# Scan phase of a five-layer network: the 4-tap convolution moved from VectorE to TensorE, the small operations of two norms from VectorE to ScalarE

## The diff under test

- The convolution's taps are multiplied into the input projection's weights once, before the phase (`wcx`); each group of 128 channels then is six matmuls over shifted tokens instead of two, and `conv_dve` with its twelve VectorE operations a block is gone. ScalarE applies bias and SiLU straight from PSUM.
- The additions of eps and the `-mean * rstd` of both norms (128x4 operations) go from VectorE to ScalarE.
- GpSimd multiplies by C in four steps instead of six, VectorE in 20 instead of 18. The decays of those four steps go to a buffer in SBUF (`spare`) and are written one step earlier.
- ScalarE loads one table for Exp and Ln by hand after the SiLU and Tanh functions. Places of other work in the step order shift on all engines; the z projection runs a block ahead for two of three groups.

```diff
-ON_POOL = (3, 7, 11, 15, 19, 23)
-GCN_AT = {11: 2, 14: 2, 15: 2, 16: 1, 17: 2, 18: 2, 19: 2, 20: 2, 21: 2, 22: 1, 23: 1}
+ON_POOL = (5, 8, 13, 16)
+SPARE = (5, 8, 13, 16)
+GCN_AT = {13: 1, 14: 2, 15: 3, 16: 3, 17: 1, 18: 1, 20: 1, 21: 1, 22: 3, 23: 3}
...
+        def conv_in(pe, i, j, f):
+            if f == 0:
+                pe.wait_ge(xnT_kept.sem, xnT_kept.at(i))
             elif f == 2:
-                pe.wait_ge(z_kept.sem, z_kept.at(i - 1))
-            bank, c = (7, DI + f * P) if z else (5 + f, f * P)
-            nc.tensor.matmul(ps[:, bank, :], win[0][:, c:c + P], xnT[j][0:P, 0, :, TAPS // 2:TAPS // 2 + SEQ],
+                pe.wait_ge(gt_kept.sem, gt_kept.at(i - 2))
+            for n in range(CTAPS):
+                nc.tensor.matmul(ps[:, 5 + f, :], wcx[:, n, f * P:(f + 1) * P], xnT[j][0:P, 0, :, n:n + SEQ],
+                                 start=(n == 0), stop=False)
+            for n in range(0, CTAPS, 2):
+                last = nc.tensor.matmul(ps[:, 5 + f, :], wcx[:, CTAPS + n // 2, f * P:(f + 1) * P],
+                                        xnT[j][0:P, 1, :, n:n + SEQ], start=False, stop=(n == CTAPS - 2))
+            last.then_inc(in_ready.sem, 1)
...
-                    if k == 7:
-                        in_proj(pe, i + 1, 1 - j, 0)
-                        in_proj(pe, i + 1, 1 - j, 1)
+                    if k == 6:
+                        conv_in(pe, i + 1, 1 - j, 0)
                     if k == 8:
-                        in_proj(pe, i + 1, 1 - j, 2)
+                        conv_in(pe, i + 1, 1 - j, 1)
+                    if k == 9:
+                        conv_in(pe, i + 1, 1 - j, 2)
...
+        def nb_c_act(act, i, j):
+            act.wait_ge(rs_c.sem, rs_c.at(i))
+            nc.scalar.activation(nrsC, rsC[j][:, 1, :], ACT.Copy, scale=-1.0).then_inc(nrs_c.sem, 1)
+            act.wait_ge(nrs_c.sem, nrs_c.at(i))
+            for t in range(TPB):
+                last = nc.scalar.activation(nbC[:, t:t + 1], mvC[:, t, 0:1], ACT.Identity, scale=nrsC[:, t:t + 1])
+            last.then_inc(nb_c.sem, 1)
...
         def xm_silu_act(act, i, j):
-            act.wait_ge(conv_ch.sem, conv_ch.at(i))
-            nc.scalar.activation(xm[j], xm[j], ACT.Silu).then_inc(xm_silu.sem, 1)
+            act.wait_ge(mo_ready.sem, mo_ready.at(i - 2))
+            for f in range(DT3):
+                act.wait_ge(in_ready.sem, in_ready.at(i, f + 1))
+                nc.scalar.activation(xm[j][:, f, :], ps[:, 5 + f, :], ACT.Silu, bias=cb[:, f:f + 1])\
+                    .then_inc(xm_silu.sem, 1)
...
         def body_act(act, i, j, front=True, back=True):
             for k in range(STEPS):
+                ahead = k + DA_AHEAD
+                if ahead < STEPS:
+                    if ahead not in SPARE:
+                        decay(act, i, ahead)
+                    if ahead + 1 in SPARE:
+                        decay(act, i, ahead + 1)
+                elif front:
+                    decay(act, i + 1, ahead - STEPS)
...
                 if k == 11:
+                    z_silu_act(act, i)
+                    if back:
+                        tanh_act(act, i - 1)
                     if front:
                         xm_silu_act(act, i + 1, 1 - j)
-                    if back:
-                        tanh_act(act, i - 1)
-                    z_silu_act(act, i)
-                    if back:
-                        half_act(act, i - 1)
+                    exp_ln_table(act)
...
-            V.tensor_scalar(pvC[:, 0, :], mvC[:, :, 1], EPS, None, ALU.add)
-            V.tensor_scalar(pvC[:, 1, :], mvC[:, :, 1], 1.0 + EPS, EPS * EPS, ALU.mult, ALU.add)\
-                .then_inc(pv_c.sem, 1)
...
-            V.scalar_tensor_tensor(out=nbC, in0=mvC[:, :, 0], scalar=-1.0, in1=rsC[j][:, 1, :],
-                                   op0=ALU.mult, op1=ALU.mult).then_inc(nb_c.sem, 1)
-
-        def conv_dve(dve, i, j, f):
...
+            V.tensor_tensor(wcx[:, 0:CTAPS, :], wcx[:, 0:CTAPS, :], cwb, ALU.mult)
+            V.tensor_tensor(wcx[0:LOW, CTAPS:, :], wcx[0:LOW, CTAPS:, :], cwb[0:LOW, 0::2, :], ALU.mult)
+            V.tensor_tensor(wcx[LOW:P, CTAPS:, :], wcx[LOW:P, CTAPS:, :], cwb[LOW:P, 1::2, :], ALU.mult)
```

More of the change, by code:

```diff
@@ L80, in pool_steps, with decay_home, decay_before @@
     return sum(n in ON_POOL for n in range(k + 1))
+def decay_home(k):
+    return 4 if k in SPARE else 2 * (sum(n not in SPARE for n in range(k)) % 2)
+def decay_before(k):
+    n = (k - 1) % STEPS
+    while decay_home(n) != decay_home(k):
+        n = (n - 1) % STEPS
+    return n
+assert (STEPS - len(SPARE)) % 2 == 0 and set(SPARE) <= set(ON_POOL)
 def nth(steps, name):
@@ L298, in build @@
         flat = lambda v: v.rearrange("p a b -> p (a b)")
-        n2w, n2b = (carve(P, D) for _ in range(2))
+        n2w, n2b = wo[:, :], lnbrow[:, :]
         zero4 = carve(P, 4)
-        half = carve(P, 1)
-        sp1 = carve(P, DT3, BT)
-        up_ = carve(P, DT3, BT)
+        half, eps1, eps2 = (carve(P, 1) for _ in range(3))
+        nrsC, nrsO = carve(P, TPB), carve(P, TPB)
+        front_rows = carve(P, 2 * DT3, BT)
+        sp1 = front_rows[:, 0:DT3, :]
+        gate = front_rows[0:KP, 2:4, :]
+        spare = front_rows[:, 4:6, :]
+        u_row = lambda f: front_rows[:, (4, 5, 3)[f], :]
+        cwb = front_rows.rearrange("p a b -> p (a b)")[:, 0:CTAPS * DI].rearrange("p (a b) -> p a b", a=CTAPS)
         zs = carve(P, DT3, BT)
@@ L544, in store @@
             sp.sem_inc(s_alone, 1)
-            for src, dst, ready in ((sp1, dts, None), (up_, us, u_kept)):
+            for src, dst, ready in ((sp1[:, f, :], dts, None), (u_row(f), us, u_kept)):
                 if ready is not None:
@@ L598, in _ @@
                     shift(sp, 2 * q + j, q, j)
-            sp.dma_start(win[0], d["win"][0:P, :]).then_inc(s_wc, 16)
-            sp.dma_start(win[1], d["win"][P:D, :]).then_inc(s_wc, 16)
+            sp.dma_start(wz[0], d["win"][0:P, DI:2 * DI]).then_inc(s_wc, 16)
+            sp.dma_start(wz[1], d["win"][P:D, DI:2 * DI]).then_inc(s_wc, 16)
+            for n in range(CTAPS):
+                sp.dma_start(wcx[:, n, :], d["win"][0:P, 0:DI]).then_inc(s_wc, 16)
+            for n in range(CTAPS // 2):
+                sp.dma_start(wcx[0:LOW, CTAPS + n, :], d["win"][P:D, 0:DI]).then_inc(s_wc, 16)
+                sp.dma_start(wcx[LOW:P, CTAPS + n, :], d["win"][P:D, 0:DI]).then_inc(s_wc, 16)
+            for f in range(DT3):
+                sp.dma_start(cws[:, f * P:(f + 1) * P].rearrange("n p -> p n"), d["vc_ch"][:, f * CTAPS:(f + 1) * CTAPS],
+                             allow_slow_non_contiguous=True).then_inc(s_wc, 16)
             sp.dma_start(vc[:, 38:42], d["norm1"]).then_inc(s_wc, 16)
@@ L627, in _ @@
             sp.sem_inc(s_alone, 1)
+            sp.wait_ge(s_wc, 16 * 44)
+            sp.sem_inc(s_alone, 1)
+            sp.dma_start(cwb.rearrange("p a b -> p (a b)"), cws.rearrange("n c -> (n c)").partition_broadcast(P))\
+                .then_inc(s_wc2, 16)
             sp.dma_start(wgcn, d["wgcn"]).then_inc(s_wc2, 16)
@@ L845, in body_gp @@
                     yz_gp(gp, i, j, 0)
-                if back and k == 18:
+                if back and k == 19:
                     root_o(gp, i - 1)
-                if back and k >= 21:
-                    tail_gp(gp, i - 1, k - 21)
+                if back and k == 22:
+                    tail_gp(gp, i - 1, 0)
+                if back and k == 23:
+                    tail_gp(gp, i - 1, 1)
+                    tail_gp(gp, i - 1, 2)
         @block.gpsimd
@@ L1212, in front_pe, with mamba_out, gate_pe @@
             for f in range(DT3):
-                in_proj(pe, i, j, f)
+                conv_in(pe, i, j, f)
             x_proj(pe, i, j)
             dt_proj(pe, i)
[L1217 to L1227, removed]
+            z_proj(pe, i, j, 0)
+            z_proj(pe, i, j, 1)
+        def mamba_out(pe, i, j, m, front=True):
+            if m == 0:
+                pe.wait_ge(yz.sem, yz.at(i))
+                pe.wait_ge(o_kept.sem, o_kept.at(i - 1))
+            if front:
+                pe.wait_ge(z_kept.sem, z_kept.at(i + 1, (1, 3)[m]))
+            for k in range(DT3):
+                last = nc.tensor.matmul(ps[0:KP, 5 + m, :], wmo[:, k, m * KP:(m + 1) * KP], xm[j][:, k, :],
+                                        start=(k == 0), stop=(k == DT3 - 1))
+            last.then_inc(mo_ready.sem, 1)
+        def gate_pe(pe, i, m):
             if m == 0:
@@ L1268, in body_pe @@
                     if k == 0:
-                        gcn(pe, i - 1, 1 - j, GCN_TAIL, GCN_TAIL + 2)
-                    if k == 1:
-                        gcn(pe, i - 1, 1 - j, GCN_TAIL + 2, 2 * CPROD)
+                        gcn(pe, i - 1, 1 - j, GCN_TAIL, 2 * CPROD)
+                    if k == 2:
+                        mamba_out(pe, i - 1, 1 - j, 0)
                     if k == 3:
[L1273 to L1279, removed]
+                        mamba_out(pe, i - 1, 1 - j, 1)
```

(132 more changed lines are left out.)

181 lines of the change are left out of this document (77 added, 104 removed).

## The program it belongs to

```python
def _layernorm(x, w, b):
    mu = jnp.mean(x, axis=-1, keepdims=True)
    var = jnp.var(x, axis=-1, keepdims=True)
    return (x - mu) * lax.rsqrt(var + EPS) * w + b

def _mamba(x, ...):                                   # x: 32 x 256 x 192
    xm, z = jnp.split(x @ m_in_w, 2, axis=-1)         # 384 channels each
    xc = depthwise_causal_conv(xm, m_conv_w) + m_conv_b   # D_CONV = 4 taps
    xm = jax.nn.silu(xc)
    dt, Bm, Cm = jnp.split(xm @ m_xproj_w, [12, 28], axis=-1)
    dt = jax.nn.softplus(dt @ m_dt_w + m_dt_b)
    dA = jnp.exp(dt[..., None] * A)                   # 16 states per channel
    dBx = dt[..., None] * Bm[:, :, None, :] * xm[..., None]
    hs = scan(lambda h, c: c[0] * h + c[1], dA, dBx)  # along the 256 tokens
    y = jnp.einsum('lbdn,bln->bld', hs, Cm) + m_D * xm
    return (y * jax.nn.silu(z)) @ m_out_w

xn = _layernorm(x, norm1_w, norm1_b)
x_gcn = xn @ gcn_w + gcn_b + conv7(xn)
x_mamba = _mamba(xn, ...)
gate = sigmoid(x_gcn @ gate_gcn_w + x_mamba @ gate_mamba_w + biases)
fused = gate * x_gcn + (1.0 - gate) * x_mamba
out = _layernorm(fused @ out_w + out_b + residual, norm2_w, norm2_b)
```

## Baseline

| | |
|---|---|
| time, median of 3 runs | 3512.76 us (3508.86 to 3517.07) |
| profiled execution, its time and its span | 3513.94 us, 3512.1 us |
| busy over the span | PE 81%, DVE 57%, ACT 40%, POOL 57% |
| busy in 100 us of the scan phase (1350 to 1450) | PE 78.88, DVE 85.69, ACT 50.76, POOL 80.14 us, granted PE clock 0.85 |
| scans (L1879) in 1700 to 2300 us | 93 + 30 = 123, so 4.88 us a step and 117.1 us a block of 24 |

### One profiled run, no edit

One profiled execution on the slowest core, in us unless ns is written; L12 is line 12 of the kernel. 1 busy time (PEld: TensorE's weight loads), 2 busy tenths in 40 slices (PEclk: granted clock), 3 DMA queues, 4 the chain that ended last, 5 costly groups with the idle time before them and its releaser, 6 DMA issues. The chain is left out here.

```text
span 3512.1 us, 45024 instructions
## 1 busy us (share of the span) xinstructions
PE 2845.4 (81%) x12060; PEld 1612.5 (46%) x12061; DVE 2009.4 (57%) x3188; ACT 1398.5 (40%) x2445; POOL 1997.7 (57%) x1133
## 2 busy tenths in 40 slices
PE   4679999847877887787878787878766669999998
PEld 3557777611222221222212221222125669999998
DVE  2212332249789878888898888888847721111111
ACT  1212222235555555455545454455423323333332
POOL 5401111137788877887779777877857733333333
PEclk8869999958888888888888888888875589999999
DMA  4300000023213321223213221222213367776675
GB/s 118 94 14 14 13 13 13 10 78 111 94 49 102 102 92 62 98 90 102 84 66 102 93 99 48 98 95 81 76 50 109 103 159 162 162 162 163 163 164 117
DMA packets 182580, 318.20 MB, mean 91 GB/s; under 512 B 29828, under 2 KB 84765, under 8 KB 182278
## 3 DMA queue, kind: packets, MB, share of 16 engines
q1 hardware_dynamic: 153734, 285.28, 26.8%
q0 software_dynamic: 28800, 32.40, 5.0%
HBM read 245.60 MB, written 59.48 MB: 87 GB/s over the span
## 5 line engine op out<-in xcount | busy, mean ns | idle before, releaser
L778 POOL TENSOR_TENSOR arena<-arena 128x1024 f32<-128x1024 f32 x336 | 787.0, 2355 | 150.5 <-PE ps L1260 150.5
L1879 DVE TENSOR_TENSOR_SCAN ps<-ps,arena 128x1024 f32<-128x1024 f32 x288 | 658.5, 2286 | 222.7 <-ACT ps L1464 210.7
L1260 PE MATMUL ps<-arena,fold 128*32 128x512 f32 x1536 | 465.3, 693 | 343.6 <-DVE arena L1870 194.2
L1464 ACT ACTIVATE ps<-arena,nega 128x510 f32<-128x510 f32 x768 | 492.0, 673 | 24.6 <-DVE arena L1879 17.3
L708 POOL DMA_INDIRECT out_dram<-arena x136 | 212.0, 1559 | 466.2 <-DMA out_dram<-arena 233.0
L1205 PE MATMUL ps<-arena,wconv 128*96 128x512 f32 (+1 forms) x704 | 413.7, 706 | 2.1 <-DVE arena L1820 2.1
L959 PE MATMUL ps<-arena 96*128 96x128 f32 x3264 | 388.2, 276 | 0.0
L959 PEld LDWEIGHTS ps<-arena 96*128 96x128 f32 x3264 | 384.0, 193 | 0.0
L1260 PEld LDWEIGHTS ps<-arena,fold 128*32 128x32 f32 x1536 | 61.8, 115 | 676.2 <-issue 403.8
L1885 DVE TENSOR_TENSOR arena<-ps,arena 128x1024 f32<-128x1024 f32 x288 | 352.6, 1224 | 11.0
L1405 ACT ACTIVATE arena<-ps 128x768 f32<-128x768 f32 x136 | 110.2, 810 | 453.9 <-PE ps L959 453.9
(11 more groups left out here) (250 smaller groups left out, 4436.7 us busy)
## 6 DMA issues: line engine op xcount, KB each, us to landing
arena<-w_dram SPq DMA_DIRECT2D x136, 576.0 KB, 4.6
arena<-dt_scratch SPq DMA_DIRECT2D x192, 256.0 KB, 3.0
arena<-u_scratch SPq DMA_DIRECT2D x192, 256.0 KB, 3.5
arena<-bc_scratch SPq DMA_DIRECT2D x120, 256.0 KB, 3.7
arena<-slots_scratch SPq DMA_DIRECT2D x136, 97.0 KB, 3.3
dt_scratch<-arena SPq DMA_DIRECT2D x48, 256.0 KB, 3.6
u_scratch<-arena SPq DMA_DIRECT2D x48, 256.0 KB, 4.1
out_dram<-H SPq DMA_DIRECT2D x16, 384.0 KB, 2.6
```

The costliest lines, as they stand in the source:

```text
L778: nc.gpsimd.tensor_tensor(hb[k % HRING], ub[q % 2], Bb[j][m].unsqueeze(1).broadcast_to([P, 2, BT]), ALU.mult)\
L1260: last = nc.tensor.matmul(ps[r:r + 32, 4, :], fold[:, :], hb[k % HRING][:, s, :], start=(m == 0), stop=(m == GROUPS - 1))
L1464: last = nc.scalar.activation(ps[:, b + s, :].rearrange("p (s t) -> p s t", s=SPB)[:, :, 1:SEQ], dtb[q % 2][:, s, :].rearrange("p (s t) -> ...
L1879: V.tensor_tensor_scan(out=buf if k in ON_POOL else da, data0=da, data1=buf, initial=0.0, op0=ALU.mult, op1=ALU.add).then_inc(scan.sem, 1)
```

## A guess before measuring

VectorE was taken to bound the scan phase: 15.0 us a block off it, less 1.5 for TensorE, times 16 gains 216 us; 3512.8 - 216 + 8 = 3305, lowered to 3290 us for shrinking decay waits, range 3190 to 3420.

## Measured

Run time went up by 1.1%.

The changed kernel takes 3552.64 us (median of 4 runs, 3551.57 to 3556.47) against 3512.1 us before: 1.0111 of the time before, 95% interval 1.0087 to 1.0135. It is slower by about 40 us where 222 us less were forecast. The profiled execution took 3553.67 us, its span is 3551.9 us.

The account below looks back on a forecast made before the run.

Parts of the forecast that it names:

- VectorE sets the pace, so what leaves it is gained: Scan phase: VectorE, busiest at 85.69 us in a hundred, sets the pace; net 15.0 us a block leaves it.
- 1.5 us a block off the gain for TensorE: Scan blocks: TensorE comes close under the new pace and its sums release the buffer ring, costing 1.5 us a block.
- The 7.5 us of work behind it: Twelve more TensorE matmuls a block at 0.62 us busy each, from about 92 to about 100 us a block.
- GpSimd loses two products as well, so it follows: Scan blocks: GpSimd, busy 80.14 us in a hundred, gives up two products and so keeps up with VectorE's faster pace.
- the convolution's 9.1 us a block: VectorE's convolution operations, 3 x (801 + 3 x 747) ns, leave it and free 9.1 us a block.
- the product kept its 1.22 us: VectorE takes on two more products a block at 1.22 us each, 2.4 us together.
- the waits for decays shrank: VectorE's wait for ScalarE's decays, about 15 us a block, was left unchanged in the sum but thought likelier to shrink.
- The 8 us for the new weights: Multiplying the taps into the weights costs 3.7 us once, with its load about 8 us.
- The three 128x4 operations of the norms: Moving them from VectorE to ScalarE frees 4.0, 2.4 and 1.8 us, 8.3 us a block; expected short on ScalarE.
- The strongest other side: TensorE's added 7.5 us a block delays state sums, GpSimd waits for ring buffers, VectorE for GpSimd: about 3630 us; no chance given.

## Afterwards

### Why the prediction was wrong

Main cause: what VectorE saved went into waiting for TensorE. The three operations a block that read TensorE's state sums waited 383 us in the changed kernel and 5.6 us before, which is more than the 185 us of work taken off VectorE and the 171 us less of waits for decays together. TensorE was late there for two reasons of about equal size. One is the twelve matmuls added to each block: with as many left out, the changed kernel took 3424 instead of 3553 us. The other is a new stall of TensorE, at the end of a hand-off from GpSimd through ScalarE: with the two GpSimd operations that fuse the branches moved two steps earlier, it took 3439 us. The two overlap: with both, and the reading operations put back to their old steps, 3371 us. How much of the common part belongs to which can't be told from these runs.

- "VectorE sets the pace, so what leaves it is gained" was the step that failed. It read the engine's busy share (85.69 us in a hundred) and took the next limits to be far enough. TensorE was busy 89.6 us in a block of 113.5 before, and its work sits unevenly: after the change, two thirds of the convolution and all of `dt_proj` (the matmuls of the softplus) stand between the first and the second of the three operations that read its sums. In that third of a block TensorE worked 35.2 us and stood still for 10.0 of the 45.2 us between the ends of the two reads (1958.9 to 2004.0 us), and VectorE worked 26.9. In the other two thirds they are closer, 31.5 against 31.0 and 31.9 against 28.6 us (means of twelve blocks). VectorE can't use its lead, since one PSUM bank holds the sums and must be read before the next third begins.
- "1.5 us a block off the gain for TensorE" was the term mis-sized most. The 7.5 us of work behind it were wrong too: twelve matmuls were priced as twelve rows of the profile, and each is two, so the same price gives 15 us, with which TensorE at about 107 us a block would have stood above the forecast pace of 104. That TensorE's busy time grew by only 6.9 us a block is luck: a row of the convolution took 0.46 instead of 0.62 us, and other groups became shorter (the state sums 446 instead of 465 us, the graph convolution 384 instead of 414) at a granted clock of 0.876 instead of 0.861. With the twelve matmuls left out again TensorE worked 9.5 us a block less and the kernel took 8.0 us a block less: most of it lay on the path.
- The hand-off was not in the sum. The change lays the gate into rows that the softplus writes, and moves the fuse operations from step 12 to 14. ScalarE then waits 8.1 us a block for GpSimd, and TensorE, in order, 5.4 us for ScalarE, ahead of sums that don't depend on any of it. With the fuse operations back at step 12 alone, 113 us came back. That is more than the stall (83 us in all): TensorE's clock also stood at its lower level for 10.2 instead of 17.1 us in the block looked at, and the same rows took it 31 us less in all.
- "GpSimd loses two products as well, so it follows" failed on the way. Its busy time went from 1997.7 to 2017.3 us; it was 1924.3 us with the decays back in PSUM. The decays moved to SBUF give four scans a block two inputs in SBUF; they took 2.69 instead of 2.28 us, and GpSimd's second fuse operation beside one 4.20 instead of 2.35. With the decays back in PSUM the kernel took 3479 instead of 3553 us, and ScalarE's wait for the fuse fell from 8.1 to 2.2 us a block. The Trainium skill has the rule, in "SBUF — State Buffer", section "Who interferes with whom": a VectorE instruction with two SBUF inputs contends with a GpSimd instruction that reads SBUF. The trace agrees: before, with one input in PSUM, the same scans took 2.28 us and no GpSimd product over 2.4 us.
- What held: the convolution's 9.1 us a block left VectorE, the product kept its 1.22 us, and the waits for decays shrank (210.7 to 39.7 us), as thought likelier. The 8 us for the new weights did not show: the first scan begins at 763.3 instead of 762.5 us. The three 128x4 operations of the norms were 3.7, 1.7 and 1.9 us over the phase, 7.3 rather than 8.3 us a block. On ScalarE the seven operations that replace them take 0.2 to 0.3 us each:

```profile
L1555 ACT ACTIVATE arena<-arena 128x1 f32<-128x1 f32 x23 | 4.9, 283 | 0.2
...
L1547 ACT ACTIVATE arena<-arena 128x4 f32<-128x4 f32 x5 | 1.4, 284 | 0.0
```

- The strongest other side was named with the right engine and the wrong link. It had the state sums late, then GpSimd short of ring buffers, then VectorE. In the trace GpSimd waits no more for the sums than before (148.2 against 150.5 us); VectorE waits for them directly, in the operation that reads them, which the change had put before the product instead of a step later. Put back alone this returned 55 us; the rest of the wait showed up at the next two places where VectorE needs what TensorE's queue feeds.
- A good part of the gain was there to be had. With TensorE's work as before the change, the fuse early, the reads at their old steps and the decays in PSUM, the kernel took 3344 us, 0.951 of before: 10.6 us a block for some 15 us of work taken off VectorE. That version leaves out four of six products of the convolution, so it doesn't compute the whole convolution and shows only the size of the gain.

### What to carry to other kernels

Before counting work taken off the busiest engine as gain, go through the places where it must meet another engine, and compare the two engines' work between each pair of meetings: the block costs about the sum of the slower ones, not the slower sum (a reading of these traces; no run measured it by itself). Before pricing a matmul by a row of the profile, count how many rows one makes. In an in-order queue look for an instruction that waits on a long hand-off and stands in front of work that others need; a new buffer overlap can make such a wait. When a buffer moves from PSUM to SBUF, check whether its reader now has two SBUF inputs beside a busy GpSimd.

### What the runs showed of the hardware

- A VectorE scan with both inputs in SBUF, 2.28 us at its shortest, took up to 10.3 us: started 1.1 us after a GpSimd operation, it ended only 2.1 us after the last of four that ran one after the other (2029.29 to 2038.58 us). The Trainium skill, in "SBUF — State Buffer", section "SBUF: two separate sides", says that whichever starts first holds the shared ports for the whole instruction. Here the waiting scan did not get in between consecutive GpSimd instructions, so the hold was four instructions long.
- The Trainium skill, in the same section, lets the lock meet a VectorE instruction with two SBUF inputs, or one in a two-port mode. Of the three 128x4 operations of the kernel before, one has two SBUF inputs; it took 0.16 us at its shortest, while GpSimd stood, and up to 5.8 us beside GpSimd. The other two have one; they took up to 2.4 and 8.1 us, and whether they ran in such a mode no run shows. That this was the ports is a reading of the trace; no run isolated it.
- Long scans of this kind can cost little: in the kernel with the fuse early, the reads late and two matmuls instead of six, putting the decays back in PSUM took 176 us of them away and returned 27 us, as VectorE then waited elsewhere.
- A stall of TensorE can cost more than its length. From 1980.3 to 1997.4 us, over stops of 3.04 and 5.40 us and the work after them, the granted clock was 0.50, and four rows of a state sum took 1.92 instead of 1.05 us.
- An f32 matmul of 512 columns stands in these profiles as two rows: twelve more in each of 16 blocks made 384 rows more.
